# Two-layer language-model tower: batch 0's second-layer projection, routing and scatter moved into attention units 4 to 7, expert pairs woven with batch 1's steps

## The diff under test

In the second layer the steps of batch 0's projection and routing start in unit 4 and come one after every five steps of attention; behind them the 32 scatters of batch 0 come as steps of their own, one after every three steps. The 64 pairs become steps of the ring (`qt` transposes, `qu` first product, `qd` second product, `qc` the sum for a token tile). They begin when attention has ended, after the transposes of batch 1's projection, and after each step of a pair one step of batch 1's projection and routing follows. The expert weights come in eight loads with six semaphores; two of them no longer wait for attention's end, and the pairs' weight copies wait only for the loads that they may need. The pairs' rows are still loaded behind all eight. Batch 1's transposed attention gets a buffer of its own, and clearing of the sorted rows is done one unit earlier.

```diff
+def expert_steps(q):
+    out = [("qt", q + 2)] if q + 2 < len(PAIRS) else []
+    if 0 <= q + 1 < len(PAIRS):
+        out.append(("qu", q + 1))
+    return out + ([("qd", q)] if q >= 0 else [])
+
+def ending():
+    out, rest = [("left",)], project_steps(1) + route_steps(1)
+    out, rest = out + rest[:4], rest[4:]
+    done = 0
+    for q in range(-2, len(PAIRS)):
+        for s in expert_steps(q):
+            out += [s] + rest[:1]
+            rest = rest[1:]
+        behind = q - GFIRST[1] - 9
+        if behind >= 0 and behind % 3 == 0 and done < GROUPS[0][1]:
+            out.append(("qc", done))
+            done += 1
+    return out + [("qc", t) for t in range(done, NT)]
...
-        seq1 = weave(seq1, seq1.index(("scores", NU - 1, 0, 0)), 1, project_steps(0) + route_steps(0))
+        seq1 = weave(seq1, seq1.index(("scores", NU // 2, 2, 0)), 5, project_steps(0) + route_steps(0))
+        seq1 = weave(seq1, seq1.index(("xeid", 0)) + 1, 3, [("xsc", 0, t, k) for t in range(8) for k in range(TOP1)])
...
-                 Steps(PLANS[1], [(RING, seq1), (WIDE, [("left",)] + project_steps(1)), ((0, 1), route_steps(1))])]
+                 Steps(PLANS[1], [(RING, seq1), (WIDE, ending())])]
...
-                    if layer == 1:
+                    if layer == 1 and v < 7:
                         clear_rows(v - 2)
+                    if layer == 1 and v == 6:
+                        clear_rows(5)
...
-            sp.wait_ge(dve_left, 5)
-            sp.wait_ge(act_left, 5)
+            sp.wait_ge(vst_in[1], NU)
             for i in range(8):
+                if i == 2:
+                    sp.wait_ge(dve_left, 5)
+                    sp.wait_ge(act_left, 5)
                 e = slice(i * E1 // 8, (i + 1) * E1 // 8)
-                sp.dma_start(wbig[:, e, :], e_w[:, e, :]).then_inc(wbig_in, 16)
+                sp.dma_start(wbig[:, e, :], e_w[:, e, :]).then_inc(wbig_in[i if i < 4 else 2 + i // 2], 16)
...
+                    elif what == "xsc":
+                        scatter(*i)
...
-            for b in range(B):
-                for t in range(8):
-                    for k in range(TOP1):
-                        scatter(b, t, k)
+            for t in range(8):
+                for k in range(TOP1):
+                    scatter(1, t, k)
...
+                def expert_weights(q):
+                    ...
+                    for i in range(6):
+                        if 4 * (i if i < 4 else 2 * i - 4) <= min(2 * j + 1, E1 - 1):
+                            dve.wait_ge(wbig_in[i], 16 if i < 4 else 32)
+                    for i in range(2):
+                        e = dve.value_load(eidi[0:1, g, 2 * j + i:2 * j + i + 1], min_val=0, max_val=E1 - 1)
+                        ins = nc.vector.tensor_copy(wbuf[:, q % NW, i, :].unsqueeze(1), wbig[:, ds(e, 1), :])
+                    ins.then_inc(w_in, 1)
...
+                def expert_turn(q, at):
+                    pe.wait_ge(xg_in[q % NXG], 16 * (q // NXG + 1))
+                    bank = ring_bank(at)
...
-            pairs(-2, len(PAIRS))
```

More of the change, by code:

```diff
@@ L114 @@
 RINGED = ("max", "maxrow", "turn", "xot", "xpr", "xtr", "xgate", "xrank", "xeid",
-          "sup", "sdn", "pt", "pu", "pd", "ytr", "lat", "pc", "vv")
+          "sup", "sdn", "pt", "pu", "pd", "ytr", "lat", "pc", "vv", "qt", "qu", "qd")
 RING, WIDE = (4, 5, 7), (4, 5, 7, 0, 1, 2, 3, 6)
@@ L310, in lm_tower @@
         oTb = arena[:, 14336:16384].rearrange("p (a k t) -> p a k t", a=2, k=KD)
+        oTb1 = ks[:, 2, :, :].rearrange("p h t -> p (h t)").bitcast(F32).rearrange("p (a k t) -> p a k t", a=2, k=KD)
         yg = oN_flat[:, 0:1024 * NYG].rearrange("p (a k d) -> p a k d", a=NYG, k=TOP1)
@@ L432, in lm_tower @@
         vst_in = [sem(f"unit_values{l}") for l in range(2)]
-        wbig_in, xs_clear = sem("expert_weights_in"), sem("sorted_rows_cleared")
+        wbig_in, xs_clear = [sem(f"expert_weights_in{i}") for i in range(6)], sem("sorted_rows_cleared")
         hit_in, eidc_in, pos_in = ([sem(f"{n}{l}") for l in range(2)]
@@ L442, in lm_tower @@
         xg_in = [sem(f"pair_rows_in{a}") for a in range(NXG)]
-        x_turned, x_cols, w_in = sem("pair_turned"), sem("pair_columns"), sem("pair_weights")
-        e_up, h_in, e_dn, y_in = sem("pair_up"), sem("pair_relu"), sem("pair_down"), sem("pair_result")
+        w_in, y_in = sem("pair_weights"), sem("pair_result")
         y_out = [sem(f"pair_stored{a}") for a in range(NY)]
@@ L631, in load_pair @@
                 if q >= NXG:
-                    sp.wait_ge(x_turned, q - NXG + 1)
+                    sp.wait_ge(mx_mm[1], STEPS[1].where[("qt", q - NXG)][0] + 1)
                 sp.dma_start(xg[:, q % NXG, :, :],
@@ L1115, in keep_values, with combine @@
                     dve.sem_inc(free[bank], 1)
+                def expert_weights(q):
+                    g, j = PAIRS[q]
+                    if j == 0:
+                        bank, n = steps.bank_uses(("xeid", g))
+                        dve.wait_ge(free[bank], n)
+                    if q >= NW:
+                        dve.wait_ge(mx_mm[1], steps.where[("qd", q - NW)][0] + 1)
+                    for i in range(6):
[5 more added lines that the diff above has]
+                    ins.then_inc(w_in, 1)
+                def combine(t):
+                    dve.wait_ge(yg_in[t % NYG], 16 * TOP0 * B + 16 * TOP1 * (t // NYG + 1))
+                    for k in range(TOP1):
+                        ins = nc.vector.scalar_tensor_tensor(h[:, t, :], yg[:, t % NYG, k, :], rx8[:, t, k:k + 1],
+                                                             h[:, t, :], ALU.mult, ALU.add)
+                        if k < TOP1 - 1:
+                            link(ins)
+                    ins.then_inc(combined, 1)
                 nc.vector.memset(r_scan[:, :, 0:16], 0.0)
@@ L1148, in attention_dve @@
                         combine0(*i)
+                    elif what == "qt":
+                        expert_weights(*i)
+                    elif what == "qc":
+                        combine(*i)
                     elif what == "ystat":
@@ L1233, in _ @@
             dve.sem_inc(dve_left, 1)
[L1235 to L1246, removed]
             attention_dve(1)
             dve.sem_inc(dve_left, 1)
[L1251 to L1270, removed]
         @block.scalar
@@ L1324, in out_half @@
                     act.wait_ge(mx_mm[layer], k + 1)
-                    nc.scalar.activation(oTb[:, c, kd, :], ps[:, bank, :], ACT.Copy).then_inc(free[bank], 1)
+                    nc.scalar.activation((oTb1 if layer and b else oTb)[:, c, kd, :], ps[:, bank, :], ACT.Copy).then_inc(free[bank], 1)
                 def batch_sd(i, b):
@@ L1407, in piece_parts, with expert_columns, expert_relu, expert_result @@
                     act.sem_inc(free[bank], 1)
+                def expert_columns(q, k, bank):
+                    act.wait_ge(mx_mm[1], k + 1)
+                    nc.scalar.activation(xgT[:, q % 2, :, :, :].rearrange("p i k t -> p (i k t)"), ps[:, bank, :],
+                                         ACT.Copy).then_inc(free[bank], 1)
+                def expert_relu(q, k, bank):
+                    act.wait_ge(mx_mm[1], k + 1)
+                    nc.scalar.activation(hT[:, q % 2, :, :].rearrange("p i t -> p (i t)"), ps[:, bank, 0:2 * P],
+                                         ACT.Relu).then_inc(free[bank], 1)
+                def expert_result(q, k, bank):
+                    act.wait_ge(mx_mm[1], k + 1)
+                    if q >= NY:
+                        act.wait_ge(y_out[q % NY], 16 * (q // NY))
+                    nc.scalar.activation(yb[:, q % NY, :, :].rearrange("p i d -> p (i d)"), ps[:, bank, :], ACT.Copy)\
+                      .then_inc(y_in, 1)
+                    act.wait_ge(y_in, q + 1)
+                    act.sem_inc(free[bank], 1)
                 for what, *i, at in steps.all:
@@ L1411, in attention_act @@
                         probs(*i)
+                    elif what == "qt":
+                        expert_columns(*i, *at[:2])
+                    elif what == "qu":
+                        expert_relu(*i, *at[:2])
+                    elif what == "qd":
+                        expert_result(*i, *at[:2])
                     elif what == "turn" and i == [NU - 1, 1]:
@@ L1484, in _ @@
             act.sem_inc(act_left, 1)
[L1486 to L1513, removed]
         @block.tensor
@@ L1531, in transposes @@
                 mm.then_inc(tr_mm, 1)
[L1533 to L1572, removed]
-                    if 0 <= q + 1 < len(PAIRS):
-                        pair_up(q + 1)
-                    if q >= 0:
-                        pair_down(q)
             def attention_pe(layer):
@@ L1672, in product @@
                             mm = pe.matmul(ps[:, bank, t * D:(t + 1) * D],
-                                           oTb[:, c, k, (2 * half + t) * P:(2 * half + t + 1) * P],
```

(33 more changed lines are left out.)

## The program it belongs to

```python
h = h + _L1_attn_ref(_layernorm(h), ...)   # causal, 16 heads of 16, then y @ w_proj + b_proj
h = h + _L1_ffn_ref(_layernorm(h), ...)

def _L1_ffn_ref(x, expert_sel, keys, values):        # 32 experts of size 128, 4 per token
    sel_logits = jnp.einsum('nd,ed->ne', xt, expert_sel)
    gates = jax.nn.sigmoid(sel_logits)
    sel_val, sel_idx = jax.lax.top_k(gates, N_HEADS)
    gate_full = jnp.zeros_like(gates).at[jnp.arange(N)[:, None], sel_idx].set(sel_val)
    scores = jax.nn.relu(jnp.einsum('nd,edf->nef', xt, keys))
    scores = scores * gate_full[:, :, None]
    out = jnp.einsum('nef,efv->nv', scores, values)
```

## Where the time went without the edit

| | before |
|---|---|
| median of 3 runs | 1047.78 us |
| profiled execution | 1046.54 us, span 1044.7 us |
| TensorE (PE) busy | 846.1 us, 81% |
| VectorE (DVE) busy | 650.3 us, 62% |
| ScalarE (ACT) busy | 505.5 us, 48% |
| GpSimd (POOL) busy | 375.0 us, 36% |
| DMA | 134.90 MB, mean 129 GB/s |

### Profiler output for the unedited kernel

The page is one execution under the profiler, slowest core; times in us unless marked ns, Lnnn a source line. Parts: engine busy times, 40 slices in busy tenths (PEclk is TensorE's granted clock), DMA queues, the critical chain, the costliest instruction groups (busy, mean ns, idle before and its releaser), DMA issues. The chain is left out here.

```text
span 1044.7 us, 15929 instructions
## 1 busy us (share of the span) xinstructions
PE 846.1 (81%) x5260; PEld 500.2 (48%) x5260; DVE 650.3 (62%) x1645; ACT 505.5 (48%) x789; POOL 375.0 (36%) x437
## 2 busy tenths in 40 slices
PE   4767889999989876967299999999978389998800
PEld 2424433333556755634134444444444378987700
DVE  2478277777438567586598888888554633345523
ACT  1230336767653587333206666666754156665500
POOL 7591600000005446637202222222215774064165
PEclk9987969999979899998569999999998689999965
DMA  5112962432404244127624677866003899798653
GB/s 142 25 56 44 158 136 40 72 48 41 132 12 158 66 133 132 43 69 144 158 34 83 122 148 163 162 142 161 3 1 145 338 290 304 240 298 265 197 157 104
DMA packets 133104, 134.90 MB, mean 129 GB/s; under 512 B 13936, under 2 KB 116512, under 8 KB 131872
## 3 DMA queue, kind: packets, MB, share of 16 engines
q1 hardware_dynamic: 123920, 107.66, 41.2%
q0 software_dynamic: 9104, 26.23, 8.7%
HBM read 73.92 MB, written 65.82 MB: 134 GB/s over the span
## 5 line engine op out<-in xcount | busy, mean ns | idle before, releaser
L1315 ACT ACTIVATE arena<-ps 128x1024 f32<-128x1024 f32 (+5 forms) x288 | 240.6, 881 | 180.8 <-PE ps L1599 179.5
L1638 PE MATMUL ps<-ks,arena 96*128 96x307 bf16 (+4 forms) x640 | 186.5, 340 | 28.4 <-DVEq L1233 21.8
L1599 PE MATMUL ps<-arena,ks 97*128 97x512 bf16 (+5 forms) x576 | 152.3, 349 | 3.6 <-DMA arena<-mT 3.0
L909 DVE TENSOR_REDUCE mA<-ps 128x1 f32<-128x512 f32 (+3 forms) x216 | 135.0, 664 | 21.8 <-PE ps L1643 12.6
L1616 PE MATMUL ps<-arena 128*32 128x512 f32 (+5 forms) x1152 | 135.4, 542 | 1.9 <-ACT arena L1315 0.6
L1638 PEld LDWEIGHTS ps<-ks,arena 96*128 96x128 bf16 x640 | 57.5, 99 | 156.3 <-issue 62.6
L909 DVE TENSOR_REDUCE mbf<-ps 128x1 bf16<-128x307 f32 x256 | 103.4, 471 | 21.2 <-PE ps L1638 20.5
L1245 DVE COPY tail<-wbig 128x512 f32 x128 | 55.9, 437 | 82.8 <-issue 49.8
L850 POOL DMA_INDIRECT oN<-sorted_y,wk_sb x64 | 62.3, 973 | 96.1 <-DMA sorted_y<-tail 66.4
L736 POOL TENSOR_TENSOR post<-eps 128x1 f32<-128x1 f32 x64 | 12.4, 194 | 215.0 <-ACT arena L1315 215.0
L1554 PE MATMUL ps<-tail 128*128 128x128 f32 x512 | 69.7, 280 | 9.6 <-ACT tail L1490 6.9
(11 more groups left out here) (225 smaller groups left out, 1434.9 us busy)
## 6 DMA issues: line engine op xcount, KB each, us to landing
ks<-sorted_x SPq DMA_DIRECT2D x64, 256.0 KB, 4.0
sorted_y<-tail SPq DMA_DIRECT2D x64, 256.0 KB, 3.1
sorted_x<-wk_sb SPq DMA_DIRECT2D x10, 1280.0 KB, 8.7
arena<-q_parts SPq DMA_DIRECT2D x96, 128.0 KB, 5.3
wbig<-in_e_w SPq DMA_DIRECT2D x8, 1024.0 KB, 16.3
q_parts<-arena SPq DMA_DIRECT2D x16, 384.0 KB, 2.5
ks<-k_parts SPq DMA_DIRECT2D x48, 128.0 KB, 7.7
sorted_x<-wk_sb SPq DMA_DIRECT2D x2, 1792.0 KB, 11.7
```

The source lines that it names most:

```text
L909: nc.vector.tensor_reduce(o, ps[:, bank, 0:per * w].rearrange("p (j k) -> p j k", j=per), AX.X, ALU.max).then_inc(free[bank], 1)
L1315: nc.scalar.activation(pT[0:n, g % 2, 2 * pair:2 * pair + 2, 0:w], ps[0:n, 2 * pair:2 * pair + 2, 0:w], ACT.Exp).then_inc(p_in[layer], 1)
L1599: mm = pe.matmul(ps[0:n, 2 * pair + j, 0:w], ks[0:QROWS + 1, a, hd, c * chunk:c * chunk + n], qs[0:QROWS + 1, a, hd, qh * QW + q0:qh * QW ...
L1638: mm = pe.matmul(ps[:, bank, j * w:(j + 1) * w], qs[0:QROWS, a, hd + j, qt * P:(qt + 1) * P], ks[0:QROWS, a, hd + j, k0:k0 + w], start=(j ...
```

## Measured

The kernel after takes 1074.11 us (median of 4 runs, 1065.48 to 1084.40) against 1046.85 us before (median of 4). So the kernel is slower by some 25 us (15 to 34). The profiled execution took 1065.48 us, the lowest of the four, with a span of 1063.7 us against 1044.7.

The account below looks back on a forecast made before the run. Path bounded by attention, weight loads, then pairs in order: attention ends near 805, pairs start near 823, 823 + 151 + 23 = 997 against 993.7; with some waits overlapping, a gain of 1 us: 1046 us, range 1023 to 1067.

Parts of the forecast that it names:

- no loss as the likeliest case: Whole kernel: within 1% of before, chance 0.42; faster by over 1% 0.31, slower by over 1% 0.27.
- 151 us for the pairs: Expert pairs: the 64 pairs themselves take 151 us, from a start near 823 us.
- 15 for batch 1's products between them: Between the pairs: batch 1's projection, formerly hidden behind the scatter, counted at 15 us, 7.1 us of matmuls among it.
- 8 for waits: Between the pairs: batch 1's steps, in order, bring some 8 us of waits for VectorE.
- the step that failed: Second layer's attention: it ends near 805 us instead of 800, after savings in the last unit and added stretch.
- attention end 15 us sooner: Attention's last unit: without added steps and their waits for VectorE chains it might end near 785 us, against 799.8.
- 8 to 10 later for the routing's VectorE chain: Attention's units: the routing's VectorE chain stretches the steps around it by an estimated 8 to 10 us.
- 12 for the scatters: Attention: 32 scatters on GpSimd want 48 us over some 36 us of steps, so late masks stretch attention by 12.
- put batch 0's matmuls there at nothing: Attention's middle units: TensorE busy 19.89 of 20 us, little fits for nothing; no separate time stated for batch 0's matmuls.
- 18 us were predicted: Between attention's end and the first pair: six of eight weight loads ahead of the first rows, an estimated 18 us.
- The rival that was priced (1032 us): GpSimd and VectorE absorb the spread steps: attention ends at 787, pairs near 979, total 1032 us; faster by over 1% 0.31.

Follow-up runs that it names:

- another run of the same pair code: Old step order restored in the new code, changed clearing kept: 1064.47 us, ratio 1.0182 to the kernel before.
- the three single repairs: Kernel after with batch 1's steps ahead of the pairs (1067.28 us), first rows ahead of six weight loads (1066.55), or batch 0's scatter left out (1067.20).
- the four traces that share its order: Kernel after (1074.11 us), and it with batch 1's steps ahead of pairs (1067.28), first rows ahead of weights (1066.55), one batch 1 step per pair (1091.65).

## Review

### Why the prediction was wrong

The prediction was 1046 us, 1023 to 1067, with no loss as the likeliest case. The kernel became some 25 us slower (ratio 1.0238, 1.0147 to 1.0329), with a median of 1074 us.

**The main cause.** Batch 0's projection and routing were moved out of attention's last unit, where TensorE had idle time, into units where it has none, and batch 1's were moved between the expert pairs, where every step of theirs stops the pairs behind it. Places are counted here from a row of maxima in unit 1 of the second layer, ahead of all that the change moves. By them attention ended 15.2 us later, the first pair came 19.5 us sooner behind it, and the 64 pairs took 187.1 us instead of 155.5: 15.2 - 19.5 + 31.6 = 27.3 us lost. The earlier start that the change was made for is small because two chains had run side by side behind attention: batch 0's scatter, 32 transfers at 1.28 us on GpSimd (793.2 to 834.0 us), and batch 1's projection and routing (its matmuls 800.8 to 833.7 us). The first pair came at 838.1 us, 4.4 us after those matmuls, when its rows were there. With the scatter moved into attention and batch 1's steps kept ahead of the pairs, the first pair came 38.1 us behind attention's end, as before: removing one chain alone gave nothing.

**The pairs: 13 us more than forecast, in three terms.** The prediction put 151 us for the pairs, 15 for batch 1's products between them and 8 for waits: 174. Measured were 187.1. The pairs alone had taken 155.5 before, 4.5 more than was put. Nearly all of the excess over before lies in the first 55 us, where 10 pairs went through instead of some 22 at the pace of before (155.5 / 64 = 2.43 us each). The products are 18.1 us busy there, not 15. The waits and the clock make some 12, not 8. (The granted clock was 0.87 on the mean of that stretch, between the full level of 2.4 GHz and the lower one; TensorE had stood 15.9 us just ahead of it and stood again inside it.) When batch 1's steps were spread to one for each pair, 24 pairs took 76.7 us, 18.3 more than their usual pace, little more than the 16.6 us of products in them, at a granted clock of 0.97. A step of batch 1 waits for a chain of short VectorE operations (5.6 us once, ahead of the ranking product), and everything behind it in TensorE's order waits too. The Trainium skill, "TensorE: Matmul & The Clock Gate", section "The mechanism", says that matmuls are not reordered; the trace agrees: the next pair's product had its weights at 863.6 us, and TensorE, which stood until 867.6 us for the ranking product, came to it at 869.7. With all of batch 1's steps put ahead of the pairs, the pairs took 160.0 us but started 18.7 us later by the count: weaving costs 27.1 us there and wins 18.7 back.

**Attention: the step that failed.** The prediction had attention end 15 us sooner with batch 0's steps gone from the last unit, then 8 to 10 later for the routing's VectorE chain and 12 for the scatters: 5 us later in all. It ended 15.2 later. The scatters were sized well: with them left out attention ended 10.6 us sooner, and TensorE's 6.9 us of waits for GpSimd's masks vanished. In that run the last unit took 32.0 us from its row of maxima instead of 54.6, a gain of 22.6 and more than was forecast; but the three steps from unit 4's row to unit 7's took 40.2, 41.9 and 33.7 us instead of 29.8, 29.8 and 29.0, a loss of 27.2. Of that loss 9.3 us are added idle time of TensorE, as much as had been put for the VectorE chain. The other 17.9 us are the moved matmuls themselves (TensorE busy 105.8 us in these units instead of 87.9). The prediction had read that TensorE is busy 19.89 of 20 us in a middle unit, and yet put batch 0's matmuls there at nothing, while it counted 15 us for the same matmuls of batch 1 between the pairs. This is its largest wrong term.

**The start of the pairs behind attention's end was right.** Six weight loads go ahead of the first rows; 18 us were predicted, 18.5 measured. With the rows issued ahead of them the first pair came 3.2 us behind attention's end, and the second layer was 11.6 us shorter by the count. The Trainium skill, "DMA: Bandwidth & Descriptors", section "Queues, rings and completion order", says that a ring's descriptors are consumed in order on each engine; the trace agrees: rows issued at 810.5 us behind six loads of 1 MB were used at 825.5. Since attention ended later than forecast, the pairs began only 4.3 us sooner than before by the count, not 15.

**The rival that was priced (1032 us)** had GpSimd and VectorE absorb the spread steps. Both parts are refuted: the scatters cost 10.6 us and the other steps 4.6 net.

**What stays open.** With the old order and the old clearing restored in the new code the kernel still took 1057.27 us, 1.0101 of before (1.0021 to 1.0182). So the moved work explains at most 22 of the 27.3 us by the count. Of the 9 us that stay by the medians, 3.9 lie ahead of the change in the traces, where the first layer's units ran at a granted clock of 0.65 instead of 0.86, and 3.7 lie in the pairs. These took 159.2 us there and 156.4 in another run of the same pair code, so the 64 pairs as ring steps cost at most a few us. Whether any of this belongs to the new code or to chance I have not told apart. By the medians the three single repairs (1066.6 to 1067.3) do not stand apart from the kernel after; their parts rest on places in one trace each, though attention's end agrees within 1.0 us in the four traces that share its order.

### What to carry to other kernels

Before taking a wait off the path, list what ran in its shadow: where two chains end within 5 us of each other, as here with batch 1's matmuls done at 833.7 us and batch 0's rows there at 838.1, each hides the other, and removing one alone gave nothing. Work that is moved has to be priced on every engine that does it, and on the bottleneck first: steps woven into one static order are free only where the engines have idle time at that place, and a step that waits for another engine stops all that stands behind it. Where executions differ by more than the effect ahead of the change (559 to 574 us here), count from the last event that the change cannot move.

### What was not expected of the hardware

Issuing transfers was slow behind four large ones: the four clearing transfers took 14.71 us to issue and the six query loads behind them 10.41, where two clearings took 3.5 and the loads 4.1 before. In the old order that alone cost TensorE 8.0 us of waiting for keys, and that unit was back at 29.8 us when the clearings were spread again. In the kernel after the same issue (14.53 us) left 0.3 us of such a wait.
